# Early probabilities added onto the unseen parts of late ones ahead of the turns

## The edit

A late row of block 4 sees no key of blocks 5 to 7, and so on, so parts of `prob_long` are zero. The late rows now lie in reversed order of blocks (7, 6, 5, 4), and so do the key blocks 5 to 7 (`PLACE`). The early probabilities of the key blocks 1 to 3 are added onto `prob_long`'s last 384 columns by a new step on GpSimd, `merge`, so that one turn carries both. A pair has 18 turns in five groups instead of 24 in six. The early probabilities of key block 0 of both heads are turned in the fifth group. The early mask becomes a tensor of its own, and the numbers of the order's tables are all new.

```diff
+PLACE = (0, 1, 2, 3, 4, 7, 6, 5)
+OWN_BLOCKS = (0, 1, 2, 3, 7, 6, 5, 4)
+MERGED = 3
...
-        self.mask = sb("mask", [P, SEQ])
+        self.mask = [sb(f"mask_{n}", [P, w]) for n, w in (("late", SEQ), ("early", HALF))]
...
-    both = [[sb(f"both_{part}{i}", [P, KB // 2, 2, ROWS], F32R) for part in "hl"] for i in range(2)]
-    late = [[sb(f"late_{part}{i}", [P, KB // 2, 2, P], F32R) for part in "hl"] for i in range(2)]
+    both = [[sb(f"both_{part}{i}", [P, TG + 1, 2, ROWS], F32R) for part in "hl"] for i in range(2)]
...
-    def turned_probs(part, p, j, c):
-        if c == 0:
-            return late[p % 2][part][:, :, j, :]
-        if c == 1:
-            return both[p % 2][part][:, 0:2, j, :]
-        return both[p % 2][part][:, 2:4, j, seen:ROWS]
+    def turned_probs(part, p, k):
+        if k == 4:
+            return both[p % 2][part][:, 0, :, 0:P]
+        blocks = both[p % 2][part][:, :, k // 2, :]
+        return blocks[:, 1:TG + 1, 0:P] if k % 2 else blocks[:, 0:TG, P:ROWS]
...
+            elif op == "merge":
+
+                pool.wait_ge(long_normed, 2 * p + k + 1)
+                pool.wait_ge(short_normed, 2 * p + k + 1)
+                unseen = prob[k][0][:, SEQ - MERGED * P:SEQ]
+                nc.gpsimd.tensor_tensor(unseen, unseen, prob[k][1][:, P:HALF], ALU.add).then_inc(merged, 1)
...
-                wait(act, t_done, 6 * (p - 1) + 3 * j + 3)
+                wait(act, t_done, 5 * (p - 1) + (5 if short else 2 * j + 2))
...
-                wait(pe, p_lo, 6 * p + k)
+                wait(pe, p_lo, 5 * p + k)
...
-                blocks = range(KB // 2, KB) if c == 0 else range(2 * c - 2, 2 * c)
-                parts = [(0, b) for b in blocks] if c == 0 else [(short, b) for b in blocks for short in (1, 0)]
-                for at, (short, b) in enumerate(parts):
-                    ins = nc.tensor.transpose(ps_t[:, at * P:(at + 1) * P], prob[j][short][:, b * P:(b + 1) * P],
-                                              sh.ident[:])
+                j = k // 2
+                if k == 4:
+                    pe.wait_ge(short_normed, 2 * p + 2)
+                    parts = [prob[head][1][:, 0:P] for head in range(2)]
+                elif k % 2:
+                    pe.wait_ge(merged, 2 * p + j + 1)
+                    parts = [prob[j][0][:, PLACE[b] * P:(PLACE[b] + 1) * P] for b in (7, 6, 5, 4)]
+                else:
+                    pe.wait_ge(long_normed, 2 * p + j + 1)
+                    parts = [prob[j][0][:, b * P:(b + 1) * P] for b in range(TG)]
+                for at, part in enumerate(parts):
+                    ins = nc.tensor.transpose(ps_t[:, at * P:(at + 1) * P], part, sh.ident[:])
...
-                pe.wait_ge(p_lo, 6 * p + 6)
+                pe.wait_ge(p_lo, 5 * p + 5)
...
-                    first = b * OWN
+                    if b < TG:
+                        row, cols, to = b, slice(b * OWN, ROWS), slice(b * OWN, ROWS)
+                    else:
+                        row, cols, to = KB - b, slice(0, (KB - b) * OWN), slice(P, P + (KB - b) * OWN)
                     for n, (x, y) in enumerate(WHOLE):
-                        probs = both[p % 2][y][:, b, :, first:ROWS] if b < KB // 2 else late[p % 2][y][:, b - KB // 2, :, first - P:P]
-                        ins = nc.tensor.matmul(out[:, :, first:ROWS], sh.tok[x][:, b, k * P:(k + 1) * P], probs,
+                        ins = nc.tensor.matmul(out[:, :, to], sh.tok[x][:, b, k * P:(k + 1) * P], both[p % 2][y][:, row, :, cols],
                                                start=(b + n == 0), stop=(b == KB - 1 and n == 2))
```

More of the change, by code:

```diff
@@ L79 @@
 CONV_AT = {
[L80 to L94, removed]
[4 rows of a table removed]
-    "gate": [[-900.45, -808.6, -301.58, -129.54], [-120.34, 1.42, 7.53, 11.18]],
-    "silu": [[-860.45, -295.43, -131.11, -128.46], [1.34, 1.38, 7.57, 16.12]],
@@ L101 @@
[L101 to L129, removed]
+    "wi_hi": [[-1869.67, -1869.34, -1868.44, -782.1]],
+    "wi_lo": [[-578.28, -559.89, -467.86, -179.26]],
+    "wo_scale": [[-179.37]],
+    "wo_hi": [[-762.66]],
+    "wo_lo": [[-110.52]],
+    "stat": [[-681.01, -589.93], [-566.21, -520.53]],
@@ new lines @@
+    "aggr": [[-590.49, -588.58], [-458.52, -396.3]],
+    "eps": [[-590, -580.52], [-456.95, -299.99]],
+    "power": [[-200.14, -200.1], [-200.06, -196.4]],
+    "norm": [[-588.39, -580.48], [-400.13, -177.89]],
+    "turn": [[-175.95, -175.91], [-157.23, -153.2]],
+    "x_hi": [[-1868.67, -1864.94], [-137.35, -137.31]],
+    "x_lo": [[-575.79, -574.1], [-155.09, -155.05]],
+    "in": [[-173.41, -166.22, -166.18, -162.6, -162.56, -162.52, -162.48, -154.36], [-135.17, -135.13, -133.17, -133.13, -46.17, -45.19, -45.15, 48.35]],
@@ new lines @@
+    "rows": [[-1842.52, -919.43, -782.06, -682.88], [-113.51, -111.13, -41.66, 6.56]],
[4 rows of a table added]
+    "gate": [[-920.88, -782.14, -764.47, -111.81], [-84.97, -20.76, 6.28, 7.66]],
+    "silu": [[-782.18, -781.93, -133.08, -113.16], [-84.46, -80.43, 5.71, 69.72]],
+    "gated": [[-196.47, -145.58, -101.45, -100.45], [-53.1, -43.08, 202.06, 247.86]],
+    "h_hi": [[-775.85, -126.65, -111.38, -111.31], [5.5, 6.9, 7.35, 110.75]],
+    "h_lo": [[-104.96, -102.07, -93.13, -93.09], [-8.28, 204.47, 336.8, 336.84]],
@@ new lines @@
+    "out": [[-50.86, -46.13], [94.31, 94.35]],
+    "x2": [[-44.71, -14.02], [243.79, 248.68]],
+    "z_aggr": [[-14.1, -12.91], [245.1, 343.04]],
+    "z_eps": [[-14.06, -12.51], [245.14, 540.37]],
+    "z_power": [[21.5, 204.62], [680.08, 701.74]],
+    "z_norm": [[-13.81, 19.16], [334.99, 789.31]],
+    "z_turn": [[53.06, 69.58], [178.28, 315.52]],
+    "h1_f": [[106.31, 114.13], [335.51, 678.43]],
+    "h1_h": [[38.68, 48], [876.48, 876.6]],
+    "h1_l": [[48.47, 209.92], [893.01, 900.15]],
@@ new lines @@
+    "exp_set": [[261.18]],
+    "own_rows": [[2.37], [102.84]],
+    "own_x2": [[6.94], [264.6]],
+    "own_stat": [[-11.52], [556.51]],
+    "own_aggr": [[16.53], [774.1]],
+    "own_eps": [[171.3], [784.42]],
+    "own_power": [[513.25], [706.97]],
+    "own_norm": [[245.06], [876.52]],
+    "own_base": [[1041.43], [1068.25]],
+    "own_turn": [[98.03], [318.26]],
+    "own_f": [[258.03], [678.7]],
+    "own_h": [[353.27], [894.98]],
+    "own_l": [[495.86], [907.13]],
+    "tokens": [[69.54, 82.92], [322.99, 790.35]],
@@ L130 @@
+    "tok_hi": [[112.78, 133.26], [679.59, 945.39]],
+    "tok_lo": [[19.51, 48.31], [903.1, 969.68]],
 }
@@ L135 @@
 PAIR_AT = {
-    "proj": [[-808.53, -805.22, -726.29, -726.25, -645.97, -645.93], [-500.07, -55.42, -16.09, -9.62, -7.69, -7.65], [-25.5, -23.71, -20.91, -14.08, -9.94, -9.9], [-26.32, -23.72, -23.68, -16.53, -12.18, -5.53], [-27.42, -21.94, -21.9, -15.43, -8.11, -5.64]],
-    "cos": [[-95.33, -56.25, -48.94, -45.48, -36.04, -36], [-57.53, -26.36, -25.37, -17.62, -12.52, -11.17], [-30.17, -9.48, -8.99, -3.99, 0.7, 0.86], [-18.24, -9.55, -7.34, -3.18, -2.06, 1.04], [-20.24, -9.32, -7.3, -2.57, -1.16, 1.16]],
@@ L144 @@
[L144 to L148, removed]
@@ L152 @@
[L152 to L157, removed]
@@ L158 @@
-    "W": [[68.8, 75.49], [71.85, 74.55], [70.76, 70.8], [73.76, 73.8], [49.09, 49.13]],
+    "proj": [[-651.13, -632.73, -536.45, -173.54, -172.22, -138.68], [-161.49, -33.62, -32.8, -12.53, -12.22, -12.14], [-38.56, -23.49, -16.02, -13.23, -9.91, -9.87], [-26.35, -25.34, -22.48, -16.07, -16.03, -14.99], [-27.02, -24.92, -20.95, -16.09, -16.05, -14.19]],
+    "cos": [[-82.65, -57.52, -46.46, -37.01, -33.59, -33.55], [-44.46, -26.68, -22.33, -17.08, -14.53, -11.69], [-20.21, -13.86, -13.74, -3.21, -2.58, -1.73], [-20.79, -10.18, -9.99, -2.18, -0.87, 1.44], [-21.01, -10.26, -6.76, -2.13, 0.92, 2.58]],
@@ new lines @@
+    "swap": [[-607.55, -270.85, -156.04, -62.07, -43.06, -43.02], [-67.38, -65.95, -21.39, -18.79, -15.62, -13.22], [-24.97, -20.08, -20.04, -17.25, -17.21, -1.58], [-21.96, -17.83, -15.07, -3.57, -2.78, -2.58], [-29.12, -16.6, -15.69, -9.15, -2.62, -2.42]],
+    "sin": [[-250.82, -240.27, -192.55, -192.51, -34.5, -34.46], [-56.93, -1.03, 1.29, 19.39, 19.47, 19.55], [0.9, 27.98, 28.22, 34.41, 34.82, 34.9], [10.01, 28.14, 28.22, 29.83, 30.52, 34.3], [10.36, 24.01, 24.88, 30.53, 36.19, 36.27]],
+    "add": [[-64.69, -52.04, -46.23, -34.74, -33.39, -32.9], [-42.66, -22.37, -17.16, -17.04, -11.65, 6.73], [-15.67, -13.78, -12.1, -3.07, -2.5, -1.31], [-17.41, -10.1, -7.33, -0.95, -0.7, 1.52], [-19.62, -8.55, -3.76, -2.07, 1.64, 5.66]],
@@ new lines @@
+    "r_hi": [[-162.4, -76.34, -51.75, -51.71, -40.69, -39.96], [-52.93, -19.5, -16.8, -15.48, 0.05, 3.07], [-23.83, -19.77, -19.54, -10.39, -0.49, 2.13], [-18.71, -14.16, -14.07, -2.74, -2.54, -2.42], [-16.72, -14.08, -14.04, -2.66, -2.03, 6.81]],
+    "r_lo": [[-52.12, -46.4, -34.63, -34.59, -32.86, -32.78], [-26.6, -21.75, -17, -15.93, -6.54, 7.66], [-14.67, -10.07, -9.99, -2.62, -1.25, 4.46], [-16.69, -3.04, -2.96, -0.91, 1.04, 2.23], [-11.32, -2.58, -2.54, 0.69, 4.02, 5.86]],
```

(106 more changed lines are left out.)

13 lines of the change are left out of this document (removed), and 8 rows, old and new, of the table CONV_AT.

## The computation

```python
x = x + _L0_attn_ref(_layernorm(x, axis=-1), ...)      # gated convolution
x = x + _L0_ffn_ref(_layernorm(x, axis=-1), ...)       # attention, then experts

def _attention(h, wq, bq, wk, bk, wv, bv, wo, bo):
    q, k, v = ...                                      # 16 heads of 128
    q = q * cos + _rotate_half(q) * sin
    k = k * cos + _rotate_half(k) * sin
    scores = jnp.einsum('bhqd,bhkd->bhqk', q, k) / math.sqrt(HD)
    causal = jnp.tril(jnp.ones((s, s), bool))
    scores = jnp.where(causal[None, None], scores, jnp.finfo(jnp.float32).min)
    probs = jax.nn.softmax(scores.astype(jnp.float32), axis=-1).astype(q.dtype)
    out = jnp.einsum('bhqk,bhkd->bhqd', probs, v)
    return out.transpose(0, 2, 1, 3).reshape(b, s, H * HD) @ wo + bo
```

## Baseline

| | |
|---|---|
| median of 3 runs | 308.71 us (308.04 to 309.12) |
| the profiled execution's own time | 308.79 us |
| its span, slowest core | 307.0 us (cores 303.8 to 307.0) |
| TensorE busy | 280.7 us (91%), 1,688 products and turns |
| VectorE, ScalarE, GpSimd busy | 227.2, 197.3, 193.7 us (74, 64, 63%) |
| granted TensorE clock by core | 0.978 to 0.994 of full speed |
| chain that ended last, by engine | TensorE 66%, VectorE 15%, ScalarE 11% |

### One profiled run, no edit

One profiled execution on the slowest core, in us unless ns is written; L12 is line 12 of the kernel. 1 busy time (PEld: TensorE's weight loads), 2 busy tenths in 40 slices (PEclk: granted clock), 3 DMA queues, 4 the chain that ended last, 5 costly groups with the idle time before them and its releaser, 6 DMA issues.

```text
span 307.0 us, 4710 instructions; the slowest of 8 cores (303.8 to 307.0 us)
## 1 busy us (share of the span) xinstructions
PE 280.7 (91%) x1688; PEld 242.5 (79%) x1688; DVE 227.2 (74%) x481; ACT 197.3 (64%) x374; POOL 193.7 (63%) x204
## 2 busy tenths in 40 slices
PE   8997898877786999999999999999999989888996
PEld 7865697865564788889898888888988979777995
DVE  2796497586899889777978887887888885422685
ACT  1466738527788779668777787787878774421160
POOL 1055978723787768568649748939746786875321
PEclk9997999789799999999999999999999999999999
DMA  6980000010040102001200400300020204012001
GB/s 152 308 286 10 0 2 1 0 68 3 0 137 1 61 9 68 2 0 67 73 0 1 139 0 2 137 0 3 26 114 0 69 0 138 1 70 68 2 0 34
DMA packets 7390, 15.77 MB, mean 51 GB/s; under 512 B 1860, under 2 KB 3912, under 8 KB 7240
## 3 DMA queue, kind: packets, MB, share of 16 engines
q1 hardware_dynamic: 7368, 15.48, 15.6%
HBM read 15.22 MB, written 0.26 MB: 50 GB/s over the span
## 4 chain that ended last, share of the span: by engine, by line
PE 66%; DVE 15%; ACT 11%; issue 3%; POOL 3%; DVEq 0%; ACTq 0%; POOLq 0%
PE b_ps_ring L987 18%; PE b_ps_ring L936 15%; PE b_ps_t L971 6%; PE b_ps_long L957 5%; ACT b_swp L837 5%; DVE a_ps_in L540 4%; PE a_ps_out L596 3%; PE b_ps_ring L998 3%; PE b_ps_w L1006 3%; PE b_ps_short L957 3%; PE a_ps_in L661 3%; PE a_ps_out L675 2%; POOL b_swp L803 2%; DVE b_ps_ring L889 2%; DVE b_ps_ring L882 1%
## 5 line engine op out<-in xcount | busy, mean ns | idle before, releaser
L837 ACT ACTIVATE b_swp<-b_ps_ring,bias 64x512 f32<-64x512 f32 (+1 forms) x96 | 58.8, 612 | 12.4 <-PE b_ps_ring L936 10.5
L803 POOL TENSOR_TENSOR b_swp<-b_swp,rope 128x512 f32<-128x512 f32 x32 | 41.3, 1291 | 35.0 <-ACT b_swp L837 34.3
L882 DVE SCALAR_TENSOR_TENSOR b_ps_ring<-b_ps_ring,bias,rope 128x512 f32<-128x512 f32 x32 | 24.1, 754 | 10.6 <-ACT b_swp L837 10.4
L889 DVE TENSOR_TENSOR b_ps_ring<-b_ps_ring,b_swp 128x512 f32<-128x512 f32 (+1 forms) x48 | 29.2, 608 | 2.4 <-POOL b_swp L803 1.3
L971 PE MATMUL b_ps_t<-ident,b_prob_long 128*128 128x128 f32 x128 | 25.8, 276 | 1.9 <-DVE b_both_l L907 1.3
L224 POOL TENSOR_TENSOR qk_l<-raw_qk,qk_h 128x512 fp32r<-128x512 f32 x20 | 26.3, 1314 | 0.5
L233 POOL TENSOR_TENSOR vo_l<-raw_vo,vo_h 128x512 fp32r<-128x512 f32 x20 | 25.6, 1286 | 0.4
L936 PE MATMUL b_ps_ring<-h_h,qk_h 128*128 128x512 f32 x64 | 22.9, 439 | 3.2 <-DVE b_k_l L893 2.1
L858 ACT ACTIVATE b_both_h<-b_ps_t 128x512 fp32r<-128x512 f32 (+1 forms) x32 | 17.4, 544 | 12.6 <-PE b_ps_t L971 12.4
L845 ACT ACTIVATE b_k_h<-b_ps_ring 128x512 fp32r<-128x512 f32 x32 | 19.1, 599 | 9.4 <-DVE b_ps_ring L889 9.3
L987 PE MATMUL b_ps_ring<-b_both_h,tok_h 128*128 128x512 f32 (+1 forms) x64 | 23.5, 367 | 1.7 <-DVE b_both_l L907 1.7
(11 more groups left out here) (238 smaller groups left out, 867.2 us busy)
## 6 DMA issues: line engine op xcount, KB each, us to landing
raw_qk<-w_qk_dram SPq DMA_DIRECT2D x10, 512.0 KB, 3.3
raw_vo<-w_vo_dram SPq DMA_DIRECT2D x10, 512.0 KB, 3.3
a_x<-x_dram SPq DMA_DIRECT2D x4, 256.0 KB, 6.3
a_wi<-w_in_t_dram SPq DMA_DIRECT2D x4, 256.0 KB, 6.3
rope<-rope_dram SPq DMA_DIRECT2D x1, 1024.0 KB, 10.6
a_wo<-w_out_t_dram SPq DMA_DIRECT2D x1, 512.0 KB, 8.2
mask<-mask_dram SPq DMA_DIRECT2D x1, 512.0 KB, 10.3
rope_own<-rope_own_dram SPq DMA_DIRECT2D x1, 256.0 KB, 10.9
```

The lines of the kernel that those rows point to most:

```text
L803: nc.gpsimd.tensor_tensor(swp[:, k % 2, 0:n], swp[:, k % 2, 0:n], table(1, r), ALU.mult).then_inc(sin_done, 1)
L837: ins = nc.scalar.activation(swp[to, k % 2, 0:n], ring("proj", k, p)[of, 0:n], ACT.Identity, bias=sh.bias[of, int(r < 2), head:head + 1])
L882: nc.vector.scalar_tensor_tensor(out=ps, in0=ps, scalar=sh.bias[:, int(r < 2), head:head + 1], in1=table(0, r), op0=ALU.add, op1=ALU.mult) ...
L889: nc.vector.tensor_tensor(ps, ps, swp[:, k % 2, 0:n], ALU.add).then_inc(added, 1)
```

## Forecast, written ahead of the run

TensorE was taken to bound the eight pairs; six fewer turns a pair save 5.3 us, less a fifth for waits and the new order: 308.7 - 4.2 = 304.5 us, between 301.5 and 308.5.

## On the chip

Change in run time: -0.8%.

The kernel takes 306.49 us (median of 7 runs, 304.91 to 306.69) against 308.82 us (7 runs, 308.04 to 309.12) for the kernel before: a ratio of 0.992, with a 95% interval from 0.9899 to 0.9941. That is 2.3 us less where 4.2 us less was forecast. Ratios, and the times given with them, are of fast executions alone; in slow ones some cores have a mean granted clock of about 0.9 or less, and the time is some per cent longer.

A forecast was written before the change was run, and what follows sets the result against it.

The forecast's parts named there:

- TensorE bounds the pairs before the change: In the eight pairs of heads, TensorE is the bound: busy 23.88 and 23.89 of 24.00 us, at full clock.
- A turn holds TensorE for 0.11 us, not for the 0.27 us that it shows: Turns on TensorE are pipelined: one shows 0.27 us, but by the spacing of starts holds the engine 0.11 us.
- Six turns a pair give 0.66 us in each of eight pairs, 5.3 us: Six of 24 turns leave each pair: TensorE gains 0.66 us a pair, 5.3 us over eight, and nothing else.
- A fifth off for waits and the new order, 1.1 us: A fifth of the 5.3 us is taken off for late turns' waits and the new order, leaving 4.2 us.
- GpSimd rises to about 19 of 24 us and stays below the bound: Added sums of 128x384 on GpSimd take about 0.97 us a head, 1.9 us a pair; GpSimd stays below the bound.
- The way to a slower kernel that the prediction named: Sums queue ahead of GpSimd's sine products; TensorE loses 1.9 us in two or three pairs: about 311 us; slower: 0.13.

## Review

### Why the direction was right and the size too large

The main cause of the measured 2.3 us: six fewer turns a pair are worth about 3.9 us here instead of 5.3, because in most pairs half of the time taken out is time in which TensorE then waits, in the steady pairs for a bank in which a key is being rotated; and the rest of the change costs about 1.4 us. Both figures come from one run: with the six turns put back (three blocks of each late half turned twice, all else as changed) the kernel took 1.0045 times the time of before, 310.2 us, against 0.992 times, 306.5 us, for the change as it is. By the intervals of the two ratios the turns are worth 3 to 5 us and the rest costs 0.8 to 2 us. Below, a pair is timed from its first product of probabilities and tokens to that of the next; the eight pairs, counted from 0, have seven such intervals.

- **TensorE bounds the pairs before the change: right.** From 178.6 to 202.9 us of the old kernel the chain of waits lies on TensorE but for 0.11 us, and a steady pair takes 24.25 us.
- **A turn holds TensorE for 0.11 us, not for the 0.27 us that it shows: right.** Groups of four take 0.44 us of the chain in both kernels, and where TensorE stays the bound six turns put back cost 0.66 us a pair. The Trainium skill ("TensorE: Matmul & The Clock Gate", Part 4: PE-mode transpose) gives about 275 ns for a bf16 turn of 128x128 within a kernel. The trace agrees on the duration for these float32 turns (276 ns), which is not the price in a stream.
- **Six turns a pair give 0.66 us in each of eight pairs, 5.3 us: the step that failed.** It took TensorE to stay the bound after its work shrank. In a steady pair of the new kernel the chain goes for some 4 us through the rotation of a key (swapped copy, sine product, sum, low part), for whose bank the next projection waits, and the pair takes 24.03 us. The turns put back add 0.33 us there, not 0.66: from the start of the turns ahead of that projection to the projection it is 0.91 us with four turns and 0.90 us with seven, so three of the six cost nothing. With the sine products cut to half their columns (1.29 to 0.74 us each) it is 0.41 us, the chain stays on TensorE and the pair takes 23.32 us: that is TensorE's own time with 18 turns, and the way through the rotation held the pair 0.7 us above it. Over the seven intervals the turns put back cost 3.2 us, and the first pair's products started 0.6 us later. Whether more banks or another order of the steps would remove the wait was not tried.
- **A fifth off for waits and the new order, 1.1 us: close in size (1.4 us), and by luck, since no row gave the fifth.** Between the pairs the sum on GpSimd is a small part: with the sums left out, the seven intervals are 0.3 us shorter. With the turns put back, the seven intervals are as long as in the old kernel (163.6 and 163.7 us: 0.94 us gained in pair 5 and 0.19 in pair 1, 0.1 to 0.4 us lost in four others), and the end is as long too, so the loss of 1.4 us lies ahead of the first pair's products. What causes it there stays open. The trace shows TensorE waiting 2.08 us for the first sum, and single cores with a mean clock of 0.994 span 303.7 to 303.9 us in the old kernel, 301.3 us in the new one, 300.0 and 300.3 us with the sums left out, but 301.6 us with the first sum moved up. This points to the sums, not to the place of the first, and rests on few cores. A part can also be the clock: it falls to half (0.50, the lower level of 1.2 GHz) ahead of the pairs on every core, but in the window from 90 to 100 us on all eight cores of the new kernel and on two of the old.
- **GpSimd rises to about 19 of 24 us and stays below the bound: right** (19.4 to 20.1 us), for the order that the change brings. The 1.29 us that priced the sum are those of a product of 512 columns, not of a sum; the sum of 384 columns took 1.02 us where 0.97 was expected. With the order of before, each sum right behind its scalings, steady pairs took 25.6 to 26.2 us, and the chain ran over the sum, a split of weights and a sine product on GpSimd. The way to a slower kernel that the prediction named exists, and the new order avoids it.

TensorE's busy time hides all this: 23.89 us of a 24 us window before, 23.73 after. The Trainium skill ("Trainium Kernel Development and Optimization", Performance Expectations) calls matmul busy time a bad metric for the distance to the limit, since matmuls are pipelined. The traces agree: windows with TensorE busy for 23.73 of 24 us went with pairs that could be 0.7 us shorter.

### What to carry to other kernels

Work taken off a saturated engine pays only down to the next longest way, and not where the engine waits anyway, so ahead of a forecast add up the latency way beside it (here a copy, a product, a sum and a split of one key between two of TensorE's steps) and see how much shorter the engine may get before that way binds. Price the removed work by putting it back as a repeat, and name the next bound by shortening one link of it. On TensorE compare starts rather than idle times: here a wait of about 0.5 us showed as 0.25 us idle, and as none with three more turns in it. Where a static order was made for one set of steps, a step added to one engine's queue can cost more than its duration: the same change in the old order, with each sum right behind its scalings, made steady pairs 1.3 to 1.9 us longer than before.
